# Expert stage: second layer as three rounded products, w2 split in place, VectorE rounding and subtracting the SiLU values

### What is the reference?

```python
k_logits, k_index = jax.lax.top_k(logits, TOPK)          # TOPK = 2, E = 8
k_prob = jax.nn.softmax(k_logits, axis=-1)
...
for e in range(E):
    we = jnp.sum(jnp.where(k_index_f == e, k_prob_f, 0.0), axis=-1)
    h = jax.nn.silu(xf @ w1[e] + b1[e]) @ w2[e] + b2[e]
    out = out + we[:, None] * h
...
x = x + gb * ffn(h)
```

### What does the change do?

The second layer's operands are each split in two: a rounded value (type float32r) and the rest, rounded too. The product becomes three, rounded by rounded, rounded by rest and rest by rounded, each one instruction. ScalarE rounds w2 at the start of the stage, VectorE (experts 0 to 5) and GpSimd (6 and 7) subtract, before their work on the tiles. In every tile VectorE rounds the SiLU values and subtracts, in two halves of 512 columns; ScalarE begins the SiLU after half of the first layer. To make room, w1's buffers (three, not four) and the SiLU values lie in rows_sb, and b2, the transposed rows and y in modrow, so that the gates are copied out of it first. The loops of TensorE and SyncE are unrolled over 6 tiles, not 4.

```diff
--- before.py
+++ after.py
@@ -189,10 +189,10 @@
         blank = sb(ctx, "blank", [P, PAY])
         pad_row = sb(ctx, "pad_row", [P, E], U32)
         w2_in = ctx.enter_context(nc.semaphore("w2_in"))
-        w2 = sb(ctx, "w2", [P, E * HID // P * D])
         with ExitStack() as c2:
 
             x1_stored = c2.enter_context(nc.semaphore("x1_stored"))
+            w2_raw = c2.enter_context(nc.sbuf_tensor("w2_raw", [P, E * HID // P * D], F32, side="right"))
             rw1 = sb(c2, "rw1", [P, KC * HID])
             rw1_hi = sb(c2, "rw1_hi", [P, KC * HID], F32R)
             rw1_lo = sb(c2, "rw1_lo", [P, KC * HID], F32R)
@@ -207,9 +207,9 @@
             rstd2 = sb(c2, "rstd2", [P, NTILE])
             stage_output(nc, a, dram, modrow, ident, rows_sb, stats2, rstd2, token_f, blank, out,
                          rw1, router_weights, pad_base, tile_first, x_back, x1_stored)
-            stage_router(nc, a, dram, modrow, ident, rows_sb, stats2, rstd2, token_f, blank, w2, w2_in, out,
+            stage_router(nc, a, dram, modrow, ident, rows_sb, stats2, rstd2, token_f, blank, w2_raw, w2_in, out,
                          router_weights, pad_base, tile_first, tile_expert, expert_f, tile_row, pad_row, x1_stored)
-        stage_experts(nc, a, dram, modrow, ident, tile_expert, expert_f, tile_row, w2, w2_in,
+        stage_experts(nc, a, dram, modrow, ident, rows_sb, tile_expert, expert_f, tile_row, w2_raw, w2_in,
                       out)
 
 
...
@@ -1288,7 +1288,7 @@
 
         @block.sync
         def _(sp):
-            w2v = w2[:, :].rearrange("p (e c n) -> p e c n", e=E, c=HID // P)
+            w2v = w2_raw[:, :].rearrange("p (e c n) -> p e c n", e=E, c=HID // P)
             for e in range(E):
                 sp.dma_start(w2v[:, e], a["w2"][e].rearrange("(c p) n -> p c n", p=P)).then_inc(w2_in, 16)
 
...
@@ -1545,19 +1545,33 @@
         ps = lambda n, s: ctx.enter_context(nc.psum_tensor(n, s, F32))
         sem = lambda n: ctx.enter_context(nc.semaphore(n))
         HC = HID // P
-        WB = 4
+        WB = 3
+        UNROLL = 2 * WB
+        HALF = HID // 2
+        W2E = HC * D
+        POOL_E = 2
         b1 = sb("b1", [P, E * HID // P])
-        b2 = sb("b2", [P, E * D])
-        w1 = sb("w1", [P, WB, KC, HID])
+        gates = sb("gates", [P, 2, D])
+        pair = lambda t: t.rearrange("p (q n) -> p q n", q=2)
+
+        b2 = modrow[:, 0:E * D]
+        rows_t = pair(modrow[:, E * D:(E + 2) * D])
+        y = pair(modrow[:, (E + 2) * D:(E + 4) * D])
+
+        w1 = rows_sb[:, 0:WB * KC * HID].rearrange("p (q k n) -> p q k n", q=WB, k=KC)
+        hid_raw = pair(rows_sb[:, WB * KC * HID:(WB * KC + 2) * HID])
+
+        w2_hi = sb("w2_hi", [P, E * W2E], F32R)
+
+        w2_lo = ctx.enter_context(nc.sbuf_tensor("w2_lo", [P, E * W2E], F32R, side="right"))
         rows = sb("rows", [P, 2, PAY])
         TR = 4
         late = sb("late", [P, TR])
         share = sb("share", [P, 2, TR])
         token = sb("token", [P, TR], U32)
         gate = sb("gate2", [P, D])
-        rows_t = sb("rows_t", [P, 2, D])
-        hid_t = sb("hid_t", [P, 2, HID])
-        y = sb("y", [P, 2, D])
+        hid_hi = sb("hid_hi", [P, HID], F32R)
+        hid_lo = sb("hid_lo", [P, HID], F32R)
         x_tr_ps = ps("x_tr_ps", [P, BLK])
         fc1_ps = ps("fc1_ps", [P, 2, HID])
         fc2_ps = ps("fc2_ps", [P, 2, BLK])
@@ -1565,15 +1579,26 @@
         w1_in = [sem(f"w1_in{p}") for p in range(WB)]
         b1_in = sem("b1_in")
         added, y_free = sem("added"), sem("y_free")
-        gate_diff_ready, gate_ready, y_sum_ready, share_step, meta_ready, waited = (
-            sem("gate_diff_ready"), sem("gate_ready3"), sem("y_sum_ready"), sem("share_step"), sem("meta_ready"),
+        w2_hi_ready, w2_lo_ready = sem("w2_hi_ready"), sem("w2_lo_ready")
+        fc1_half, fc2_half, hid_hi_ready, hid_lo_ready = (
+            sem("fc1_half"), sem("fc2_half"), sem("hid_hi_ready"), sem("hid_lo_ready"))
+        gates_kept, gate_ready, y_sum_ready, share_step, meta_ready, waited = (
+            sem("gates_kept"), sem("gate_ready3"), sem("y_sum_ready"), sem("share_step"), sem("meta_ready"),
             sem("e_waited"))
         waited_dve = sem("e_waited_dve")
-        x_tr_mm, rows_t_ready, fc1_mm, hid_t_ready, fc2_mm, y_ready = (
-            sem("x_tr_mm"), sem("rows_t_ready"), sem("fc1_mm"), sem("hid_t_ready"), sem("fc2_mm"), sem("y_ready"))
+        x_tr_mm, rows_t_ready, fc1_mm, hid_raw_ready, fc2_mm, y_ready = (
+            sem("x_tr_mm"), sem("rows_t_ready"), sem("fc1_mm"), sem("hid_raw_ready"), sem("fc2_mm"), sem("y_ready"))
         block = ctx.enter_context(nc.Block())
 
-        XTR_0, RT_0, FC1_0, HT_0, FC2_0, YS_0, Y_0, META_0, FREE_0 = 2, 1, WB, 2, 2, 2, TR, 2, TR
+        XTR_0, RT_0, FC1_0, HR_0, FC2_0, YS_0, Y_0, META_0, FREE_0 = 2, 1, WB, 4, 2, 2, TR, 2, TR
+        FC2H_0, LO_0 = 2, 4
+
+        def low_half(eng, e):
+
+            part = ds(e * W2E, W2E)
+            eng.wait_ge(w2_hi_ready, e + 1)
+            eng.tensor_tensor(w2_lo[:, part], w2_raw[:, part], w2_hi[:, part].bitcast(F32), ALU.subtract
+                              ).then_inc(w2_lo_ready, 1)
 
         @block.sync
         def _(sp):
@@ -1590,11 +1615,13 @@
                     sp.dma_start(w1[:, u % WB, :, :], src.rearrange("z p k n -> (z p) k n")
                                  ).then_inc(w1_in[u % WB], 16)
 
-            skewed(sp, NET, 0, WB, step)
+            skewed(sp, NET, 0, UNROLL, step)
 
         @block.gpsimd
         def _(pool):
             pool.sem_inc(y_free, FREE_0)
+            for e in range(E - POOL_E, E):
+                low_half(pool, e)
             with pool.Fori(0, NET // TR) as i:
                 for u in range(TR):
                     n = i * TR + u
@@ -1610,6 +1637,7 @@
             pe.sem_inc(x_tr_mm, XTR_0)
             pe.sem_inc(fc1_mm, FC1_0)
             pe.sem_inc(fc2_mm, FC2_0)
+            pe.sem_inc(fc2_half, FC2H_0)
 
             def step(m, u, active):
                 if active(0):
@@ -1623,45 +1651,62 @@
                     n, p, q = m - 1, (u - 1) % 2, (u - 1) % WB
                     pe.wait_ge(w1_in[q], (n // WB) * 16 + 16)
                     pe.wait_ge(rows_t_ready, n + (RT_0 + 1))
-                    pe.wait_ge(hid_t_ready, n + (HT_0 - 1))
+                    pe.wait_ge(hid_raw_ready, n * 2 + (HR_0 - 2))
                     for hc in range(HC):
                         for k in range(KC):
                             mm = pe.matmul(fc1_ps[:, p, hc * P:(hc + 1) * P], w1[:, q, k, hc * P:(hc + 1) * P],
                                            rows_t[:, p, k * P:(k + 1) * P], start=(k == 0), stop=(k == KC - 1))
+                        if hc == HC // 2 - 1:
+                            mm.then_inc(fc1_half, 1)
                     mm.then_inc(fc1_mm, 1)
                 if active(2):
                     n, p = m - 2, u % 2
                     e = pe.value_load(tile_expert[0:1, ds(n, 1)], min_val=0, max_val=E - 1)
                     if isinstance(n, int) and n == 0:
                         pe.wait_ge(w2_in, 16 * (E + 1))
-                    pe.wait_ge(hid_t_ready, n + (HT_0 + 1))
+                        pe.wait_ge(w2_lo_ready, E)
                     pe.wait_ge(y_sum_ready, n + (YS_0 - 1))
                     for hc in range(HC):
-                        mm = pe.matmul(fc2_ps[:, p, 0:D], hid_t[:, p, hc * P:(hc + 1) * P],
-                                       w2[:, ds(e * (HC * D) + hc * D, D)], start=(hc == 0), stop=(hc == HC - 1))
+                        if hc % (HC // 2) == 0:
+                            pe.wait_ge(hid_lo_ready, n * 2 + (hc // (HC // 2) + 1 + LO_0))
+                        terms = ((hid_hi, w2_hi), (hid_hi, w2_lo), (hid_lo, w2_hi))
+                        for j, (hid, w2) in enumerate(terms):
+                            mm = pe.matmul(fc2_ps[:, p, 0:D], hid[:, hc * P:(hc + 1) * P],
+                                           w2[:, ds(e * W2E + hc * D, D)],
+                                           start=(hc == 0 and j == 0), stop=(hc == HC - 1 and j == len(terms) - 1))
+                        if hc == HC // 2 - 1:
+                            mm.then_inc(fc2_half, 1)
                     mm.then_inc(fc2_mm, 1)
 
-            skewed(pe, NET, 2, WB, step)
+            skewed(pe, NET, 2, UNROLL, step)
 
         @block.scalar
         def _(act):
-            act.sem_inc(hid_t_ready, HT_0)
+            act.sem_inc(hid_raw_ready, HR_0)
 
             act.dma_start(b1[:, :], a["b1_cols"]).then_inc(b1_in, 16)
+            act.wait_ge(w2_in, 16 * E)
+            for e in range(E):
+                part = ds(e * W2E, W2E)
+                act.activation(w2_hi[:, part], w2_raw[:, part], ACT.Copy).then_inc(w2_hi_ready, 1)
+            act.wait_ge(gates_kept, 2)
             act.dma_start(b2[:, :], a["b2"].partition_broadcast(P)).then_inc(w2_in, 16)
             act.wait_ge(b1_in, 16)
 
             def step(m, u, active):
                 if active(1):
```

(39 more changed lines are left out.)

### What does the profiler show before the change?

The page is one execution under the profiler, slowest core; times in us unless marked ns, Lnnn a source line. Parts: engine busy times, 40 slices in busy tenths (PEclk is TensorE's granted clock), DMA queues, the critical chain, the costliest instruction groups (busy, mean ns, idle before and its releaser), DMA issues. The chain is left out here.

```text
span 1990.2 us, 33837 instructions
## 1 busy us (share of the span) xinstructions
PE 1816.4 (91%) x10812; PEld 1081.1 (54%) x10813; DVE 1206.4 (61%) x2523; ACT 1234.4 (62%) x1294; POOL 512.6 (26%) x535
## 2 busy tenths in 40 slices
PE   4779999999999889999999997599379999999997
PEld 1333434334333334343333335488379999999997
DVE  6557787888778668787777776766322233333322
ACT  1257999999899779999999991144123322233332
POOL 0554322222222432311000002305602222221222
PEclk8878999999999889999999998799689999999999
DMA  4697756674532776656934206712366666666663
GB/s 155 196 195 184 167 122 126 137 155 88 108 94 67 153 180 142 146 108 129 211 65 73 44 6 189 223 64 76 108 221 176 182 178 182 180 184 185 178 182 76
DMA packets 186102, 280.31 MB, mean 141 GB/s; under 512 B 18512, under 2 KB 120784, under 8 KB 183824
## 3 DMA queue, kind: packets, MB, share of 16 engines
q1 hardware_dynamic: 170640, 256.80, 51.7%
q0 software_dynamic: 13440, 17.97, 4.8%
q10 hardware_dynamic: 1920, 4.23, 0.6%
HBM read 213.90 MB, written 65.03 MB: 140 GB/s over the span
## 5 line engine op out<-in xcount | busy, mean ns | idle before, releaser
L978 DVE SCALAR_TENSOR_TENSOR probs<-probs,scal,bil_ps 128x512 f32<-128x512 f32 (+1 forms) x1152 | 790.2, 716 | 270.8 <-PE bil_ps L829 213.8
L908 ACT ACTIVATE probs<-probs 128x2048 f32<-128x2048 f32 (+1 forms) x288 | 522.6, 1815 | 90.4 <-DVE probs L978 89.9
L901 ACT ACTIVATE probs<-raw_ps 128x2048 f32<-128x2048 f32 (+1 forms) x288 | 509.0, 1768 | 26.6 <-PE raw_ps L812 17.8
L829 PE MATMUL bil_ps<-u_mv,w_st 50*128 50x512 f32 (+3 forms) x1280 | 461.0, 455 | 15.0 <-DVE probs L978 6.1
L829 PEld LDWEIGHTS bil_ps<-u_mv,w_st 50*128 50x128 f32 x1280 | 196.0, 188 | 504.0 <-DVE probs L978 417.1
L1662 ACT ACTIVATE hid_t<-fc_ps,b 128x128 f32<-128x128 f32 x576 | 156.3, 383 | 402.9 <-PE fc_ps L1629 223.8
L848 PE MATMUL o_ps<-probs,v_sb 128*32 128x512 f32 (+3 forms) x2560 | 301.0, 552 | 26.1 <-POOL probs L726 17.2
L812 PE MATMUL raw_ps<-q_mv,k_st 64*128 64x512 f32 (+3 forms) x1280 | 271.0, 395 | 7.6 <-DMA q_mv<-q_split 4.6
L1629 PE MATMUL fc_ps<-rows_t,w 128*128 128x128 f32 x2304 | 270.4, 276 | 0.0
L1629 PEld LDWEIGHTS fc_ps<-rows_t,w 128*128 128x128 f32 x2304 | 264.4, 193 | 0.1
L1640 PE MATMUL fc_ps<-w,hid_t 128*128 x1152 | 260.4, 380 | 0.0
(11 more groups left out here) (215 smaller groups left out, 1378.8 us busy)
## 6 DMA issues: line engine op xcount, KB each, us to landing
w<-in_w SPq DMA_DIRECT2D x80, 1024.0 KB, 6.1
q_mv<-q_split SPq DMA_DIRECT2D x128, 128.0 KB, 8.1
k_st<-k_split SPq DMA_DIRECT2D x48, 256.0 KB, 8.4
rows<-x_rows SPq DMA_DIRECT2D x72, 130.0 KB, 2.2
v_rows<-rows_sb SPq DMA_DIRECT2D x8, 1024.0 KB, 8.2
o_t<-o_sb SPq DMA_DIRECT2D x32, 256.0 KB, 9.0
k_st<-k_split SPq DMA_DIRECT2D x16, 512.0 KB, 8.5
v_sb<-v_rows SPq DMA_DIRECT2D x8, 1024.0 KB, 13.6
```

Source lines behind the costliest of these rows:

```text
L829: mm = pe.matmul(bil_ps[:, hd % 2, column:column + width], w_st[row:row + BIAS_ROWS, b, kt * P:(kt + 1) * P], u_mv[row:row + BIAS_ROWS, p, ...
L901: act.activation(probs[:, s % NBUF, :, first:BLK], raw_ps[:, :, first:BLK], ACT.Tanh).then_inc(tanh_ready, 1)
L908: act.activation(scores, scores, ACT.Exp).then_inc(exp_ready, 1)
L978: dve.scalar_tensor_tensor(scores, scores, scal[:, ALPHA:ALPHA + 1], bil_ps[:, hd % 2, first:BLK], ALU.mult, ALU.add).then_inc(sum_ready, 1)
```

### How long did it take before?

| | |
|---|---|
| median of 3 runs | 1998.66 us (1991.38 to 1998.83) |
| profiled execution, its own time | 1991.92 us |
| span in the trace | 1990.2 us |
| busy in the span | PE 91%, PEld 54%, DVE 61%, ACT 62%, POOL 26% |
| mean granted TensorE clock | 0.952 of full |
| expert stage | first instruction 1447.2 us after the start of the span, first second-layer product 1465.1 us, last VectorE instruction 1980.1 us |
| granted clock, 1460 to 1960 us | 1.00 |
| engines, 1600 to 1900 us | PE 300.0 us busy, PEld 281.3, DVE 93.8, ACT 89.0, POOL 65.4; DMA share 0.66, 182 GB/s |
| second-layer weight loads (L1640) | 0.191 us each |

### What was expected?

The prediction took TensorE to bound the expert stage. Its terms, -64 for the shorter second layer, +6 for VectorE, +9 at the start and +3 at the end, gave -46 us: 1951 us expected, between 1934 and 1972.

### Faster or slower?

New time over old: 0.9846, so faster.

The changed kernel takes 1965.78 us in the median (1956.78 to 1969.26), the kernel before, with one more run, 1995.19 us; the ratio is 0.9846, with a 95% interval of 0.9805 to 0.9887. The kernel is faster by 29.4 us; 46 us were forecast from a sum, and the time lies in the stated range. The gain is clear of its interval, but it is 1.5%, less than the 2% from which a change counts as faster here; the forecast gave faster 0.91 and same only 0.03. The two profiled spans are 1990.2 and 1963.7 us, 26.5 us apart; the 2.9 us between the two differences lie within the scatter of the runs (12.5 us for the changed kernel).

A forecast was written before the change was run, and what follows sets the result against it.

The forecast's parts named there:

- TensorE bounds the stage, before and after: Expert stage: TensorE sets the pace, 7.25 us a tile before, 6.36 us after, while VectorE waits.
- The second layer falls from 3.62 to 2.73 us, 0.89 us a tile: Expert stage, TensorE: 24 rounded products replace eight full-precision ones, saving 0.89 us a tile, 64 us over 72 tiles.
- A rounded product scales with its columns, from 512 to 256: Second layer: the router's 0.227 us for 512 columns was taken to give 0.114 us for 256.
- the strongest way to slower: Second layer: products go at the weight load's 0.19 us, pace 8.1 us, kernel about 2075 us; slower had 0.06.
- VectorE nearly ties with TensorE, so 6 us are given back: Expert stage: four added passes bring VectorE to about 6.3 us a tile; pace allowed 6.45 us, giving back 6 us.
- The start costs 9 us: Start of expert stage: VectorE's six subtractions, 2.3 us each, delay the first tile by about 9 us.
- its end of the subtractions, 1464 us: Start of expert stage: VectorE's six subtractions ahead of its first copy of rows were to end near 1464 us.
- The end costs 3 us: End of expert stage: the last tile's split follows the tile before it, exposed for about 3 us.

### Why was the forecast right in its sign and too large in its size?

The main cause of the measured 29 us is that TensorE, which sets the pace of the expert stage, needs 2.95 us for the second layer of a tile in place of 3.46 us, and comes to it 0.08 us sooner after the first layer; over 70 tiles the stage becomes 41.4 us shorter, and 16 us are given back, 12.7 at its start and 3.2 at its end. The time went from 1995.19 to 1965.78 us, 1.5%, where 46 us were forecast. With the fp32 product alone put back, all rounding and splitting kept, the pace returned from 6.66 to 7.25 us and the kernel took 2007.62 us, a ratio of 1.006 (1.0035 to 1.0085) to the kernel before.

- **TensorE bounds the stage, before and after: right.** A fourth rounded product (rest by rest, 8 more instructions a tile) added 0.92 us to each tile and 66.5 us to the span, in one run. VectorE waits 1.2 to 1.4 us a tile for TensorE. SiLU and the loads of w1 stayed hidden as forecast: TensorE has no gap in the middle of the stage.
- **The second layer falls from 3.62 to 2.73 us, 0.89 us a tile: wrong in size, and the main miss, 41.4 us in place of 64.** It fell by 0.51 us from start to start, and another 0.08 us came off between the first layer and the second: 0.59 us. Both ends of the difference were off. The 3.62 us were the duration of a merged row, up to the end of the last product; from the row's start to the next instruction of TensorE it is 3.46 us (1704.40 to 1707.86). And 24 products took 2.95 us: 0.119 us each where half of 512 columns' 0.227 us gave 0.114, and 0.09 us more behind the first.
- **A rounded product scales with its columns, from 512 to 256: nearly right, but 256 is where it ends.** With every product cut to 128 columns, they followed each other at 0.112 us, and the kernel took 2154.94 us. So the strongest way to slower, a product too short for its weight load, named a limit that is there with a wrong number: the weight load lasts 0.19 us in its row, but products with their loads follow each other at 0.112 us. That the load and not the product sets this floor is not shown: no run separates the two. The Trainium skill, page "TensorE: Matmul & The Clock Gate", section "LDWEIGHTS (loading the stationary operand)", gives a load the number of its columns divided by 1.2, in ns; for 128 columns that is an estimated 107 ns, and the 0.112 us measured here come near it.
- **VectorE nearly ties with TensorE, so 6 us are given back: wrong.** Its work on a tile goes from 1700.91 to 1706.41 us, 5.5 us, not 6.3: the four added passes over 512 columns take 2.1 us (1702.03 to 1704.16) in place of 2.9. The rounding takes 0.42 us and not the 0.72 us of a three-operand instruction of that size; the subtraction takes 0.69. The Trainium skill's page "VectorE: DVE Perf Modes", section "The perf-mode tier table (the rule you actually need)", puts a copy of fp32 values within SBUF at twice the speed of an addition of two tensors; the 0.42 and 0.69 us agree if 0.16 us of each, the time of a 128x1 addition here, is taken as fixed: an estimated 0.26 and 0.53 us are left. That this term was wrong made the forecast better and not worse, which was luck: it took 6 us from a gain that was put 22.6 us too high.
- **The start costs 9 us: 12.7 measured.** The subtractions were priced right, at 2.28 us each without GpSimd. What was missed is that GpSimd's two aren't free beside VectorE's six. GpSimd's first began at 1459.99 us and took 4.69; VectorE's sixth, begun at 1460.2, took 6.59 us, a wait of 4.3 and its own 2.28; GpSimd's second waited for it and took 6.59 us too; and VectorE's 128x1 addition, 0.16 us elsewhere, took 3.73 us, until GpSimd was done. VectorE's copy from PSUM, between the two, took its usual 0.41 us beside GpSimd's second. With GpSimd's subtractions left out (and ScalarE copying in their place), VectorE's six took 13.3 us and not 17.6, and the first second-layer product came 5.9 us earlier in the stage. So without this the start would have cost some 7 us. The forecast's 9 us were themselves loose: its end of the subtractions, 1464 us, lies 10 us behind the first copy of before, and it doesn't speak of the 2.37 us that TensorE waited for the second tile's rows in the kernel before and that fall away in the changed one. The Trainium skill, page "SBUF — State Buffer", section "SBUF: two separate sides", says that the port pair shared by the two engines is "an exclusive lock, not a bandwidth split", held for a whole instruction; the durations here agree. Of the 5.9 us, 4.3 are the first copy of rows. About 1 us is TensorE's clock: the first tile's first layer took 6.00 us in the changed kernel (granted clock 0.60 in the mean) and 5.05 us with GpSimd's subtractions left out (0.73). Another 0.45 us is a wait of TensorE for the third tile's rows, whose load waited for the held 128x1 addition.
- **The end costs 3 us: measured 3.2, but not as foreseen.** The last tile's products wait 2.48 us for VectorE's split. After this wait TensorE's granted clock fell: the products follow each other at 0.12 us until 1950.3 us and at 0.213 us from then on, which is 256 columns at the lower level, 1.2 GHz. That added about 1.5 us: 4.63 us from the first start to the last end of the 24 products, against 3.11 for the tile before. Without it the two last second layers would have taken 6.2 us and not the 7.07 of the kernel before, 0.85 less. So 2.48 - 0.85 + 1.52 make the 3.2 us; the forecast counted shorter layers for all 72 tiles and had nothing for the clock, so that its 3 us fit is luck in part. Why the clock fell only after the wait was over was not tested.

In the terms of the sum: -41.4 and no VectorE term, in place of -64 + 6; 12.7 in place of 9; 3.2 in place of 3; and 1.0 us less behind: -26.5 us of span in place of -46.

### What carries over to other kernels?

Read what an instruction group costs from its start to the start of the next group on the same engine, not from its duration: here 3.46 against 3.62 us, times 72 tiles, 11.5 us. Before a price is scaled to fewer columns, look for the pace at which products with weight loads of their own can follow each other (0.112 us here): from 256 columns to 128 such a product gains almost nothing. Subtractions over SBUF operands on VectorE and on GpSimd don't add up: one of GpSimd held VectorE's for 4.3 us, and GpSimd's next waited for VectorE's in turn. That VectorE alone would have been about as fast (8 times 2.28 us are 18.2 us, against the 17.6 us of its six) is worked out, not measured.

### What was not expected of the hardware?

- Products of 128, 256 and 512 rounded columns, each with its own weight load, follow each other at 0.112, 0.119 and 0.227 us at full clock; at the lower clock 256 columns take 0.213 us.
- A subtraction of GpSimd over SBUF operands holds up even a VectorE addition of one element per partition: 3.73 us for 0.16 us of work.
- A wait of 2.48 us of TensorE was followed by a granted clock of 0.64 in the mean of the next 4.7 us, as the windows view shows (of the engines, TensorE alone; the clock is the figure behind its count):

```profile
1946.90:1949.30 2.40, 0.00 (x0) 1.00 0.00 0
1949.30:1954.00 4.70, 4.63 (x24) 0.64 0.25 28
```
